# Four-layer kernel: the reciprocal deviations of the last three norms spread over the partitions by DMA through memory, in place of TensorE products, and the loops written out

## The edit

In stages 1, 2 and 3, for every group but the last of stage 3, the four products of `bc` are gone. The SyncE queue instead waits for the power, stores the 128 x 4 reciprocal deviations to a row in memory (elements of 4 bytes), waits for that store, and reads the row back to all 128 partitions, 512 float32 each, into a tile of its own; `xo` reads that tile in place of PSUM. In stages 1 and 3 `xo` stands 14 and 13 units behind `pow` instead of 6, in stage 2 at the unit ("kv", 3, 1) instead of ("num", 1, 3), and the router's steps `logit`, `sig` and 0 move back by one to two units. The power of a group also waits for the store of the group before. The loops of stages 1 and 3 are written out.

```diff
--- before.py
+++ after.py
@@ -212,8 +212,8 @@
 TAIL2_AT = (
     ("y0", ("num", 0, 1)), ("y1", ("num", 0, 2)), ("wo0", ("U", 0, 0)), ("wo1", ("U", 0, 1)), ("wo2", ("kv", 2, 1)),
     ("wo3", ("kv", 2, 3)), ("r", ("kT", 2, 0)), ("sq", ("kT", 2, 1)), ("var", ("num", 1, 1)), ("ve", ("num", 1, 1)),
-    ("pow", ("num", 1, 1)), ("bc", ("num", 1, 3)), ("xo", ("num", 1, 3)),
-    ("logit", ("kv", 3, 0)), ("sig", ("kv", 3, 1)), (0, ("kT", 3, 0)), (1, ("num", 2, 0)), (2, ("num", 2, 1)),
+    ("pow", ("num", 1, 1)), ("xo", ("kv", 3, 1)),
+    ("logit", ("kv", 3, 3)), ("sig", ("kT", 3, 0)), (0, ("kT", 3, 1)), (1, ("num", 2, 0)), (2, ("num", 2, 1)),
     (3, ("num", 2, 2)), (4, ("num", 2, 3)), (5, ("den", 2, 0)), (6, ("U", 2, 0)), (7, ("U", 2, 1)),
     (8, ("num", 3, 1)), ("cwT", ("num", 3, 3)), ("cw", ("den", 3, 0)),
 )
@@ -271,10 +271,10 @@
 TAIL = (
     (),
     (("h1", 2), ("d0", 6), ("h2", 0), ("d1", 1), ("d2", 2), ("r", 3), ("sq", 1),
-     ("var", 2), ("ve", 0), ("pow", 1.5), ("bc", 6), ("xo", 0)),
+     ("var", 2), ("ve", 0), ("pow", 1.5), ("xo", 14)),
     tuple((name, LOOP2.index(u)) for name, u in TAIL2_AT),
     (("h1", 0), ("d0", 2), ("h2", 2), ("d1", 1.5), ("d2", 2.5), ("r", 2), ("sq", 3),
-     ("var", 3.5), ("ve", 0.5), ("pow", 0), ("bc", 6), ("xo", 0)),
+     ("var", 3.5), ("ve", 0.5), ("pow", 0), ("bc", 0), ("xo", 13)),
 )
 SLOTS = (tuple(slice(k, min(k + 5, NPAIR[0] + 1)) for k in range(0, NPAIR[0] + 1, 5)),
          tuple(slice(k, min(k + 3, NPAIR[1] + 1)) for k in range(0, NPAIR[1] + 1, 3)))
@@ -282,6 +282,11 @@
 DRAIN = ("h1", "d0", "h2", "d1", "d2")
 
 ROUTE_OPS = ((2, 3, 3, 1, 1, 1, 3, 3, 4), (4, 3, 3, 3, 2, 1, 3, 3, 4))
+
+
+def rows_by_dma(stage, g):
+
+    return stage > 0 and not (stage == 3 and g == NG - 1)
 
 
 def following(stage, g):
@@ -344,16 +349,9 @@
             main(1, 0, 0, hooked0([(name, g, at) for name, at, g in TAIL0_END]))
         else:
             main(stage, 0, 0, hooked(stage, stage - 1, NG - 1, 1))
-        main(stage, 1, 1, hooked(stage, stage, 0, 0))
-        if stage % 2 == 0:
-            for g in range(2, NG - 2):
-                main(stage, g, g % 2, hooked(stage, stage, g - 1, 1 - g % 2))
-        else:
-            with eng.Fori(0, (NG - 4) // 2) as b:
-                main(stage, b * 2 + 2, 0, hooked(stage, stage, b * 2 + 1, 1))
-                main(stage, b * 2 + 3, 1, hooked(stage, stage, b * 2 + 2, 0))
-        main(stage, NG - 2, 0, hooked(stage, stage, NG - 3, 1))
-        main(stage, NG - 1, 1, hooked(stage, stage, NG - 2, 0, LAST2 if stage == 2 else None))
+        for g in range(1, NG):
+            units = LAST2 if stage == 2 and g == NG - 1 else None
+            main(stage, g, g % 2, hooked(stage, stage, g - 1, 1 - g % 2, units))
     for name, _ in TAIL[3]:
         tail(3, NG - 1, 1, name)
 
@@ -479,6 +477,8 @@
         yn = arena3[:, 0:2048].rearrange("p (b q h t) -> p b q h t", b=2, q=4, h=2)
         rb = arena3[:, 2048:4096].rearrange("p (b q h t) -> p b q h t", b=2, q=4, h=2)
         den_rows = nc.dram_tensor("den_rows", (2, 4, 16, 2, CH), F32)
+        rstd_rows = nc.dram_tensor("rstd_rows", (NC, CH), F32)
+        rstd_wide = sb("rstd_wide", [P, GROUP])
 
         r = sb("r", [P, GROUP])
         sq = sb("sq", [P, GROUP])
@@ -563,6 +563,7 @@
         c_kT, c_mask = sem("c_kT_ready"), sem("c_masked_ready")
         c_num, c_yn, c_add = sem("c_numerator_ready"), sem("c_numerator_read"), sem("c_state_added")
         d_den = [sem(f"c_denominator_rows_stored{b}") for b in range(2)]
+        d_rstd, d_rows = sem("rstd_stored"), sem("rstd_rows_spread")
         d_rb = [sem(f"c_denominator_rows_spread{b}") for b in range(2)]
         c_den = sem("c_denominator_step")
         c_empty = {"er": c_er, "v": c_v, "kT": c_kT, "mask": c_mask, "den": c_den, "add": c_add}
@@ -667,6 +668,15 @@
                         hook(u)
 
             def tail(stage, g, par, k):
+                n = tails(stage, g)
+                if k == "pow" and rows_by_dma(stage, g):
+                    sp.wait_ge(t_rs, n + 1)
+                    sp.dma_start(rstd_rows[:, :].rearrange("c t -> t c"), rstd[:, :], allow_slow_non_contiguous=True)\
+                      .then_inc(d_rstd, 16)
+                    sp.wait_ge(d_rstd, 16 * (n - NG + 1))
+                    sp.wait_ge(t_xo, n)
+                    sp.dma_start(rstd_wide[:, :], rstd_rows[:, :].rearrange("c t -> (c t)")[None, :].to_broadcast([P, GROUP]))\
+                      .then_inc(d_rows, 16)
                 if k == "xo" and stage == 3:
                     sp.wait_ge(*stored(3, g))
                     sp.dma_start(out[:, cols(g)], XT[:, cols(g)]).then_inc(d_out, 16)
@@ -985,7 +995,7 @@
                         pe.wait_ge(t_r, n + 1)
                     pe.wait_ge(t_sq, n + 1)
                     variance(t_var)
-                elif k == "bc":
+                elif k == "bc" and not rows_by_dma(stage, g):
                     pe.wait_ge(t_rs, n + 1)
                     spread(t_bc)
                 elif k == "logit":
@@ -1552,8 +1562,13 @@
                     dve.wait_ge(t_var, n + 1)
                     dve.tensor_scalar(var[:, :], T[:, 0:NC], 1e-5, None, ALU.add).then_inc(t_ve, 1)
                 elif k == "xo":
-                    dve.wait_ge(t_bc, n + 1)
-                    dve.tensor_tensor(XT[:, cols(g)], r[:, :], T[:, :], ALU.mult).then_inc(t_xo, 1)
+                    if rows_by_dma(stage, g):
+                        dve.wait_ge(d_rows, 16 * (n - NG + 1))
+                        spread_rstd = rstd_wide
+                    else:
+                        dve.wait_ge(t_bc, NG + 1 if stage else g + 1)
+                        spread_rstd = T
+                    dve.tensor_tensor(XT[:, cols(g)], r[:, :], spread_rstd[:, :], ALU.mult).then_inc(t_xo, 1)
                 elif isinstance(k, int):
                     route(i, rn, k)
 
@@ -1676,6 +1691,8 @@
                     pool.tensor_tensor(rstd[:, :], var[:, :], minus_half[:, :], ALU.pow).then_inc(a_rs, 1)
                 elif k == "pow":
                     wait_apart(pool, t_ve, n + 1, passed_pool)
+                    if stage:
+                        wait(pool, d_rstd, 16 * (n - NG))
                     pool.tensor_tensor(rstd[:, :], var[:, :], minus_half[:, :], ALU.pow).then_inc(t_rs, 1)
 
             pool.memset(rbias[1][:, :], PAD).then_inc(init_pool, 1)
```

## What the kernel has to compute

```python
def _layernorm(x, axis=-1, eps=1e-05):
    m = jnp.mean(x, axis=axis, keepdims=True)
    v = jnp.var(x, axis=axis, keepdims=True)
    return (x - m) / jnp.sqrt(v + eps)
...
    # x: (4, 1024, 128) float32
    x = _layernorm(x + _L0_attn_ref(x, ...))   # stage 0: chunked decayed linear attention, 16 heads of 8
    x = _layernorm(x + _L0_ffn_ref(x, ...))    # stage 1: 32 routed experts of inner size 64 and a shared MLP
    x = _layernorm(x + _L1_attn_ref(x, ...))   # stage 2: causal linear attention, 16 heads of 64
    x = _layernorm(x + _L1_ffn_ref(x, ...))    # stage 3: 16 routed experts of inner size 64 and a shared MLP
    return x
```

## Baseline

| | us |
|---|---|
| median of three runs | 1438.93 (1437.9 to 1440.1) |
| the profiled execution's own time | 1432.78 |
| its span | 1430.8 |
| TensorE busy in the span | 1347.8 (94%) |
| VectorE busy | 873.1 (61%) |
| ScalarE busy | 629.1 (44%) |
| GpSimd busy | 373.7 (26%) |
| 345 to 716 us (about stage 1), 371.00 us | TensorE 365.13, VectorE 208.03, granted clock 0.99 |
| 716 to 1245 us (about stage 2), 529.00 us | TensorE 496.13, VectorE 319.72, granted clock 0.98 |
| 1245 to 1431 us (about stage 3), 186.00 us | TensorE 172.95, VectorE 94.20, granted clock 0.98 |
| VectorE waiting ahead of the product with the spread denominators, stage 2 (L1355), for its DMA | 13.4, in 9 waits |
| TensorE's longest wait for that product of VectorE | 9.7, in one wait |

### Profiler output for the unedited kernel

One profiled execution on the slowest core, in us unless ns is written; L12 is line 12 of the kernel. 1 busy time (PEld: TensorE's weight loads), 2 busy tenths in 40 slices (PEclk: granted clock), 3 DMA queues, 4 the chain that ended last, 5 costly groups with the idle time before them and its releaser, 6 DMA issues.

```text
span 1430.8 us, 28780 instructions
## 1 busy us (share of the span) xinstructions
PE 1347.8 (94%) x11058; PEld 944.3 (66%) x11058; DVE 873.1 (61%) x2079; ACT 629.1 (44%) x1140; POOL 373.7 (26%) x341
## 2 busy tenths in 40 slices
PE   7999998789999999989999999999999996799997
PEld 3656665556777777757766676666767674477775
DVE  4577778697655555545547474747475754755553
ACT  3433333254544444455535353544444431444443
POOL 1112111135656555640000000000000000256564
PEclk9999999999999999989999999999999997999999
DMA  6010000000000000010111120211111111000000
GB/s 235 6 56 1 1 2 1 1 1 1 1 1 1 0 0 1 1 50 18 37 34 40 30 45 25 49 24 46 29 41 34 36 34 34 0 9 16 7 15 15
DMA packets 27795, 34.95 MB, mean 24 GB/s; under 512 B 4016, under 2 KB 25528, under 8 KB 26936
## 3 DMA queue, kind: packets, MB, share of 16 engines
q1 hardware_dynamic: 27672, 33.25, 8.4%
HBM read 29.05 MB, written 4.19 MB: 23 GB/s over the span
## 4 chain that ended last, share of the span: by engine, by line
PE 62%; DVE 9%; ACT 4%; issue 3%; POOL 2%; DMA 1%; POOLq 0%; ACTq 0%; SPq 0%; DVEq 0%
PE bank L682 12%; PE bank L684 11%; PE bank L683 11%; PE bank L880 5%; PE bank L858 4%; PE bank L976 4%; PE bank L871 3%; PE bank L806 2%; PE bank L899 2%; PE bank L938 2%; PE bank L892 2%; PE bank L844 2%; PE bank L932 1%; POOL h_lo L1582 1%; ACT ft L1149 1%
## 5 line engine op out<-in xcount | busy, mean ns | idle before, releaser
L1342 DVE TENSOR_TENSOR ft<-fs,bank 128x512 f32<-128x512 f32 x192 | 132.1, 688 | 184.7 <-PE bank L684 180.0
L1125 ACT ACTIVATE fs<-bank 128x512 f32<-128x512 f32 x208 | 124.4, 598 | 269.0 <-PE bank L684 268.9
L1582 POOL TENSOR_TENSOR h_lo<-y_or_h,h_hi 128x512 fp32r<-128x512 f32 x144 | 185.4, 1290 | 216.5 <-ACT h_hi L1038 216.0
L682 PE MATMUL bank<-x_hi_r,w_hi 128*128 128x512 f32 x480 | 206.4, 430 | 12.9 <-DVE arena L1355 9.7
L684 PE MATMUL bank<-x_hi_r,w_lo 128*128 128x512 f32 x480 | 192.3, 401 | 0.0
L683 PE MATMUL bank<-x_lo,w_hi 128*128 128x512 f32 x480 | 191.4, 399 | 0.0
L1148 ACT ACTIVATE fs<-bank 128x512 f32<-128x512 f32 x128 | 77.1, 602 | 169.3 <-PE bank L684 169.3
L726 PE MATMUL bank<-arena 128*128 128x512 f32 x256 | 129.5, 619 | 3.8 <-ACT arena L1057 3.8
L1266 DVE TENSOR_TENSOR probs<-bank,cst 128x512 f32<-128x512 f32 x128 | 87.7, 690 | 63.9 <-PE bank L726 61.8
L1383 DVE TENSOR_TENSOR probs<-bank,cst 128x512 f32<-128x512 f32 x128 | 82.2, 685 | 71.0 <-PE bank L858 70.8
L682 PEld LDWEIGHTS bank<-x_hi_r,w_hi 128*128 128x128 f32 x480 | 92.4, 193 | 41.8 <-issue 13.1
(11 more groups left out here) (196 smaller groups left out, 2621.7 us busy)
## 6 DMA issues: line engine op xcount, KB each, us to landing
arena<-den_rows SPq DMA_DIRECT2D x64, 256.0 KB, 5.6
w_ffn<-in_w SPq DMA_DIRECT2D x1, 3264.0 KB, 19.7
den_rows<-rden SPq DMA_DIRECT2D x32, 64.0 KB, 1.5
out<-XT SPq DMA_DIRECT2D x8, 256.0 KB, 2.1
XT<-in_x SPq DMA_DIRECT2D x1, 1792.0 KB, 9.2
w_ffn<-in_w SPq DMA_DIRECT2D x1, 1728.0 KB, 7.0
w<-in_w SPq DMA_DIRECT2D x1, 1536.0 KB, 6.6
w<-in_sel SPq DMA_DIRECT2D x1, 1152.0 KB, 12.5
```

The source lines that it names most:

```text
L682: pe.matmul(out_, w, x, start=start, stop=False)
L1125: act.activation(fs[:, s % 2, :], bank[s % 2][:, :], ACT.Silu).then_inc(f_s[i], 1)
L1342: dve.tensor_tensor(dst, fs[:, s % 2, :], bank[2 + s % 2][:, :], ALU.mult).then_inc(f_t[i], 1)
L1582: pool.tensor_tensor(h_lo[:, s % 3, :], fh[s % 3], h_hi[:, s % 3, :].bitcast(F32), ALU.subtract).then_inc(f_hl[i], 1)
```

## A guess before measuring

TensorE was taken to bound the kernel where the change acts. Removing 23 spreads (-20.7 us), a further -1 and +4 given back summed to -17.7 us, for a forecast of 1421 us, range 1414 to 1431.

## Timing with the edit

Slower: a run takes 11.3% more time than it did.

The changed kernel takes 1598.66 us (median of four runs, 1595.58 to 1600.77) against 1439.51 us before (four runs as well). The ratio is 1.1126, with a 95% interval of 1.1102 to 1.1151: it is 11% slower. The profiled execution has a span of 1593.8 us against 1430.8.

The account below looks back on a forecast made before the run.

Parts of the forecast that it names:

- TensorE bounds the kernel, and a spread costs it 0.90 us: Stages 1 to 3: TensorE is busy nearly throughout; removing 23 spreads at 0.90 us each takes 20.7 us off its queue.
- Store and read-back take 7.1 us together, by the nearest rows: Added transfers: a 64 KB store at 1.5 us plus a pair's read-back at 5.6 us, 7.1 us in sum.
- VectorE comes to `xo` at about the right time, with a stall under 1 us: Most groups: tile lands near 522.7, VectorE arrives about 521.4 plus a lag of one or two; stall under 1 us.
- The two banks per product mostly hide a stall: At `xo` in most groups: VectorE's stall of under 1 us is mostly hidden by the two banks per product.
- In stage 2 the denominators behind the SyncE queue cost 2 us: Stage 2: the SyncE queue waits for the power ahead of a chunk's already late denominators, giving back some 2 us.
- At the turn to stage 3 VectorE stalls for some 3 us: Turn to stage 3: the step stands only five units behind the power, so VectorE stalls some 3 us.
- Writing the loops out gives a microsecond or two: Loops written out: may give a further microsecond or two beyond the spreads' 20.7 us.
- -20.7 - 1 + 4: Whole kernel: 20.7 us gained from spreads, 1 more gained, 4 given back; in sum -17.7 us.
- The way to the other side: Stages 1 and 3: round trip near 10 us, VectorE waits 3 us in 15 groups, near 1455 us; slower 0.07.

## Afterwards

### Why the prediction was wrong

The measured cause of the 11%: the reciprocal deviations are stored with tokens and chunks transposed, so each store goes out in 512 pieces of 4 bytes and takes 8.2 to 10.5 us until the read-back can be issued. With the read-back's 3.2 to 5.1 us and VectorE's start the round trip is about 13 us (13.1 in the group looked at). VectorE comes to `xo`, its product with the spread deviations, only 6.4 us behind the end of the power in stage 1 and 3.2 in stage 3. It works in order, so it stands 23 times, 149.7 us in all, and TensorE behind it. With the store in 128 adjacent pieces of 16 bytes and nothing else altered the kernel took 1427.6 us instead of 1598.66 (and computed other numbers, as the deviations were no longer transposed).

- "TensorE bounds the kernel, and a spread costs it 0.90 us": right. With `xo` of stage 1 placed 26 units behind the power, and the slow store kept, nobody waited for the tile there: the group period of stage 1 was 40.08 us against 41.0 before the change, and the kernel took 1542.02 us. But the 20.7 us of 23 spreads are only gained where the round trip is hidden. With 16-byte pieces stage 1 was 6.4 us shorter than before the change and stage 2 5.3; the turn to stage 3 was 3.8 us longer and stage 3 0.9.
- "Store and read-back take 7.1 us together, by the nearest rows": this is the step that failed. The nearest row was a store of 64 KB that landed in 1.5 us. The prediction named the pieces of 4 bytes and gave them no price; they were the price. The read-back was sized well enough: 4.6 us against the 5.6 of the pair in the rows. Store, wait and read-back took 13.1 us.
- "VectorE comes to `xo` at about the right time, with a stall under 1 us": wrong by 6 us in stage 1 for that reason, and by 9 in stage 3. VectorE's own place was forecast well in stage 1: it came 10.1 us behind the variance's start, where the prediction had 9.5 and a lag of one or two. In stage 3 a second error was added, which the kernel with the store in 16-byte pieces lays bare, as there VectorE still stood for 2.1 to 2.5 us. Of its timeline, a group of stage 3:

```profile
1372.80 1.02 PE L942 MATMUL bank<-cst,sq 128*128 128x1 f32 x8
...
1377.11 1.01 POOL L1696 TENSOR_TENSOR rstd<-var,minus_half 128x4 f32<-128x4 f32 x1
...
1383.47 1.19 DVE L1571 TENSOR_TENSOR XT<-r,rstd_wide 128x512 f32<-128x512 f32 x1 [2.13 <-DMA rstd_wide<-rstd_rows]
```

  The power ends 5.3 us behind the variance's start there, not 3.7 as in the group of stage 1 that the sum was made from; VectorE is at `xo` at 1381.34, 8.5 us behind the variance's start and so only 3.2 us behind the power.
- "The two banks per product mostly hide a stall": of VectorE's 6.7 us in a group of stage 1 they hid 1.3, and what they let through cost more than itself. TensorE stood for 5.4 us and then ran at half its clock, which took another 2.0 us; the prediction had no term for that.
- "In stage 2 the denominators behind the SyncE queue cost 2 us": a side matter. VectorE's waits for them grew from 13.4 to 18.9 us, and with 16-byte pieces they were 13.1, so it was the length of the store that made them grow. Stage 2 grew by 32.2 us. The prediction had no stall at `xo` there; TensorE stood 14.4 us in six of its groups at the router's product, which reads what `xo` writes.
- "At the turn to stage 3 VectorE stalls for some 3 us": it stood 9.3 us, again by the length of the store; with 16-byte pieces it was 1.7.
- "Writing the loops out gives a microsecond or two": not seen. The kernel before with its loops written out and nothing else took 1438.17 us against 1434.88, a ratio of 1.0022 (0.9999 to 1.0046). They neither give anything that shows nor explain the loss.
- The sum "-20.7 - 1 + 4": the terms named on the side of the loss are 3 us for the turn and 2 for stage 2, which is 5 and not 4, and the stalls of the other groups stand at nothing. One microsecond matters little beside the miss.
- The way to the other side was named, as a round trip near 10 us with 1455 us in sum. The mechanism was the right one, with too small a trip (13.1 us came), without stage 2, and without the slow clock; 15 stalls of 3 us on top of the forecast of 1421 us also give 1466 and not 1455, unless the banks hide some of each, which it does not say. It was given 0.07 together with all other ways to a slower kernel.

### What to carry to other kernels

Price a transfer by its pieces before its bytes: a store of 2 KB in 512 pieces took 8.2 us or more until the next transfer could be issued, where one of 64 KB landed in 1.5, and the same 2 KB in 128 adjacent pieces took 1.4 to 2.5. Where a value takes a round trip through memory, subtract the trip from the distance between producer and consumer on each engine's own timeline, stage by stage, since an engine in order stops everything behind the consumer. And count what the stop does to TensorE's clock on top of the stop: here 2.0 us on 5.4.

### What the runs showed of the hardware

- A store of 128 x 4 float32 took 8.2 to 10.5 us in 512 scattered pieces of 4 bytes and 1.4 to 2.5 in 128 adjacent ones of 16, from its issue to that of the transfer that waits for it. This is four times the pieces for about five times the time.
- The granted clock in the 2 us behind a stop of TensorE was 0.50 in all seven groups of stage 1, where it had stood for 5.2 to 5.7 us, and 0.50, 0.75 and 0.82 behind the stops of 4.2, 4.0 and 3.6 us at the router's product in stage 2.
- The product `xo` took 0.68 to 0.69 us in VectorE when it read one operand from PSUM, and 1.08 us in stage 1 when both came from SBUF while GpSimd ran its subtraction (518.10 to 519.40 in the kernel with 16-byte pieces). In the changed kernel both came from SBUF too, but GpSimd had run dry while VectorE stood, and the product took 0.69. The Trainium skill states this in "SBUF — State Buffer", section "SBUF: two separate sides": a VectorE operation with two inputs there and a GpSimd operation that reads there lock each other out, and whichever starts first keeps the port for its whole length. The trace agrees nearly: the product started at 518.87 and ended at 519.95, 0.55 us behind GpSimd's end at 519.40, where alone it takes 0.69, so by this one group it was not held for quite the whole length.
